# A two-layer transformer on one core: repeated-row loads kept apart from indirect transfers, a third buffer and products by tokens in the second layer's experts, a mask in 64-row halves

## The chip, the core and the metric

The kernel runs on one core of one Trainium2 chip. A core has five engines with an instruction stream each: PE (TensorE, matrix products, with the loads of its stationary operand shown apart as PEld), DVE (VectorE), ACT (ScalarE), POOL (GpSimd) and SP (SyncE, which here only issues DMAs). The metric is the device time of one execution in microseconds (us). Before the change it was 1859.01 us, the median of three runs (1850.46 to 1859.53).

## The reference

The input is 32 sequences of 256 tokens with 128 features, 8192 tokens in all. Two layers follow each other; layer normalisation comes ahead of each, and in a layer the attention and the mixture of experts read the same normalised input and both add to the residual:

```python
x = L0_attn_x
xn = _layernorm(x)
x = x + _L0_attn_ref(xn, ...) + _L0_ffn_ref(xn, ...)
xn = _layernorm(x)
x = x + _L1_attn_ref(xn, ...) + _L1_ffn_ref(xn, ...)
```

Layer 0's attention is causal softmax attention with 16 heads of 8 features (`scores = where(causal_mask, -1e12, q k^T / sqrt(8))`). Layer 0's experts are 16 gated networks 128-64-128 of which each token takes its best 2, weighted by the router's probabilities, and one shared network. Layer 1's attention is a delta rule: for each of 16 heads an 8x8 state goes through the tokens,

```python
state = state * (1 - beta * k k^T) + beta * v k^T
out_t = einsum('bhij,bhj->bhi', state, q_t)
```

and its output is normalised, gated and projected. Layer 1's experts are 4 usable networks `silu(x w1) * (x w3) @ w2` with 704 hidden features, again the best 2 for each token.

## The kernel before

The tokens are cut into 16 chunks of 512. Every stage of every chunk has a name, and a planner in Python (class `Plan`, filled in `table()`) writes one order of stages for each engine ahead of the launch: each stage gets a due time `t`, the stages that it comes after with a latency for each (a DMA's landing, a signal), and a cost for each engine. The planner plays this out and emits `ORDER` for each engine and `BANKS`, the PSUM banks that each PE stage takes from a ring of seven (R) and a single one (Y). On the chip the engines run these lists in order, and semaphores hold what isn't ready.

The stages, in the order of their first start:

- A (0 to about 115 us): load a chunk, normalise, route, transpose, store.
- Routing (DVE; `RA0` to `RC4`) and `SC`: POOL scatters token rows by indirect DMA (L1372) into `xs_dram`, sorted by expert.
- Layer 0's attention, two sequences a chunk. For each pair of heads `B1` forms the scores once for their maxima: products of 128 and 256 columns on two 64-row groups of PE (L919, L922), then a mask of -1e30 above the diagonal, added by a product with an identity over all 128 rows (L925), for each of the two PSUM banks; DVE takes the maxima (L1927). `BM` transposes them, `B2` forms the scores again (L945, L948), ACT exponentiates (L1539), POOL zeroes what lies above the diagonal (L1383), `BP` multiplies by the values.
- Layer 0's experts, 48 tiles of 512 rows: `FT0`, `FU0` and `FD0`. `FD0` (L906) is four products for a tile with the hidden activations of 128 tokens as the stationary operand, on 64 rows.
- Sums: `CG` gathers the experts' rows back by indirect DMA (L1351), `C1` to `C3` add, normalise and route for layer 1; `SC` 16 to 31 scatter again.
- Layer 1's experts, 38 tiles in two groups (23 and 15). `LF1` loads a tile and its expert's weights (SP, L1272 to L1282), into two buffers. `FT1` transposes, `FC1` makes six chunks of hidden features from products of 512 columns (L822 to L824), `FW` (L1065) multiplies each chunk down: `fd1` (128 hidden features by 128 outputs) is the stationary operand and 512 tokens move. ACT takes the sum out of bank Y (`FY1`, L1668) and PE turns it with four transposes (`FZ1`, L838) into rows by token, which ACT takes out (L1674) and stores.
- The delta rule, chunk by chunk between those tiles. `LK` (SP, L1249) loads `q_rows` by eight DMAs, in two halves of four: each repeats a head's row of q over eight partitions. `D2` and `DS` form the terms, DVE scans (L2028) and reads (L2038, which waits for `q_rows`), POOL sums (L1392). `D3e` projects by four times three products of 128 columns (L822 to L824 again).
- Final gathers `EG` (POOL, L1351), sums `E1` (L1753) and the store of the output.

SP's list holds the loads and `LK`. POOL's list holds the indirect transfers, the selects of the attention and the sums of the delta rule, so each of them stands behind the others. All DMAs share 16 DMA engines.

## Time and profile before

| what | value |
|---|---|
| median of three runs | 1859.01 us (1850.46 to 1859.53) |
| profiled execution: own time | 1851.7 us |
| its span | 1850.0 us |
| mean granted clock of TensorE | 0.887 of full speed |
| DMA moved | 354.43 MB, 192 GB/s on the mean |

The span is the stretch that the trace covers; the remaining 1.7 us of the execution's own time lie around it. The granted clock is 1.00 where PE is given 2.4 GHz and 0.50 where it is given 1.2 GHz; a value between is a mean over a stretch with both. The page divides the span into 40 slices of 46 us, and a digit gives the busy tenths of a slice. "Idle before" in brackets is how long an engine stood still ahead of an instruction and what let it go on; "remote" there means that no engine of this profile's named instructions did.

### The profile page before, as it was taken

The page shows a single profiled execution, that of the slowest core. Times are in us where ns is not written, and L with a number is a line of the kernel's source. Part 1 is how long each engine was busy: PE and PEld are TensorE (multiplying, and loading weights), DVE is VectorE, ACT ScalarE, POOL GpSimd, SP SyncE. Part 2 cuts the span into 40 slices and gives each one's busy share as a digit, 9 for nine tenths or more (in the row PEclk, how much of TensorE's full clock was granted, in tenths as well). Part 3 has the DMA queues.
Part 4 walks back from the last instruction along what each step waited for, and adds up shares of the span by engine and source line. Part 5 has one row for each costly group of instructions (what it writes and reads, how often), then busy time and mean ns, then how long its engine had stood idle before and what let it go on. Part 6 is the DMA issues. An engine that isn't in the chain of part 4 may idle for free. (4 is left out here: it accounts for less than half of the span.)

```text
span 1850.0 us, 29800 instructions
## 1 busy us (share of the span) xinstructions
PE 1513.0 (82%) x9766; PEld 944.9 (51%) x9766; DVE 1396.1 (75%) x2664; ACT 978.7 (53%) x1600; POOL 912.8 (49%) x973
## 2 busy tenths in 40 slices
PE   4965887898788988888866999879999889899731
PEld 3842444455455534444444666556666556566521
DVE  6877765577667867776777788758778779798796
ACT  4722564575555654454644456455655555456541
POOL 5247756625554364676785114741121555431386
PEclk9866988999889978888978999989999999999865
DMA  8856897988877655566447565666556675776342
GB/s 262 269 149 190 236 303 231 261 216 236 243 222 219 185 142 142 146 186 161 126 127 235 181 206 160 204 181 200 162 170 181 203 224 180 213 236 207 83 108 79
DMA packets 277945, 354.43 MB, mean 192 GB/s; under 512 B 32272, under 2 KB 204304, under 8 KB 272416
## 3 DMA queue, kind: packets, MB, share of 16 engines
q1 hardware_dynamic: 237600, 287.92, 55.1%
q0 software_dynamic: 17056, 33.66, 6.4%
q10 hardware_dynamic: 23136, 30.94, 4.8%
q8 instruction: 80, 1.31, 0.3%
q14 instruction: 73, 0.60, 0.1%
HBM read 197.48 MB, written 122.68 MB: 173 GB/s over the span
## 5 line engine op out<-in xcount | busy, mean ns | idle before, releaser
L1392 POOL TENSOR_TENSOR o_acc<-o_acc,read 128x512 f32<-128x512 f32 x112 | 145.8, 1302 | 379.4 <-DVE read L2038 378.2
L1372 POOL DMA_INDIRECT xs_dram<-sc_in,pos x256 | 262.3, 1024 | 108.0 <-issue 69.2
L1351 POOL DMA_INDIRECT gat<-ys_dram,pos x256 | 264.9, 1035 | 85.6 <-issue 58.1
L1927 DVE TENSOR_REDUCE row_max<-R 128x6 f32<-128x768 f32 x256 | 240.4, 952 | 86.0 <-PE R L925 57.6
L1383 POOL TENSOR_SCALAR_AFFINE_SELECT probs<-probs 128x512 f32<-128x512 f32 x256 | 169.2, 661 | 229.2 <-ACT probs L1539 223.6
L1539 ACT ACTIVATE probs<-R 128x768 f32<-128x768 f32 x256 | 205.4, 809 | 124.4 <-PE R L948 89.2
L1065 PE MATMUL Y<-hid,fd 128*128 128x512 f32 x456 | 242.1, 612 | 7.7 <-DVE hid L2076 7.5
L822 PE MATMUL R<-fhl,fw 128*128 128x512 f32 x418 | 229.6, 549 | 15.1 <-DVE fhl L2066 14.7
L2076 DVE TENSOR_TENSOR hid<-R,sil 128x512 f32<-128x512 f32 x228 | 156.1, 687 | 61.8 <-ACT sil L1658 43.2
L1658 ACT ACTIVATE sil<-R 128x512 f32<-128x512 f32 x190 | 112.8, 596 | 141.3 <-PE R L824 113.5
L2028 DVE TENSOR_TENSOR_SCAN state<-dw 128x512 f32<-128x512 f32 x128 | 168.1, 1314 | 10.9 <-ACT dw L1627 7.2
L2022 DVE TENSOR_TENSOR dw<-R,nb 128x1024 f32<-128x1024 f32 x128 | 154.8, 1215 | 20.6 <-PE R L1027 11.5
L824 PE MATMUL R<-fhl,fw 128*128 128x512 f32 x418 | 167.4, 400 | 0.0
L823 PE MATMUL R<-fhl,fw 128*128 128x512 f32 x418 | 166.9, 399 | 0.0
L1627 ACT ACTIVATE dw<-dw 128x510 f32<-128x510 f32 x128 | 80.1, 627 | 110.9 <-DVE dw L2022 97.3
L822 PEld LDWEIGHTS R<-fhl,fw 128*128 128x128 f32 x418 | 80.9, 194 | 84.1 <-issue 48.3
L925 PE MATMUL R<-causal,ident_b 128*128 128x256 bf16 x512 | 113.4, 308 | 0.0
L1335 POOL TENSOR_TENSOR rstd<-veps,mhalf 128x4 f32<-128x4 f32 x48 | 52.9, 1101 | 122.7 <-DVE veps L1726 115.8
L945 PE MATMUL R<-Q,K 51*128 51x256 bf16 x512 | 77.6, 302 | 43.5 <-ACT probs L1539 26.6
L823 PEld LDWEIGHTS R<-fhl,fw 128*128 128x128 f32 x418 | 81.1, 194 | 43.4 <-issue 32.9
L960 PE MATMUL Y<-probs,V 128*9 128x256 f32 x1024 | 96.2, 426 | 8.2 <-POOL probs L1383 8.2
L1065 PEld LDWEIGHTS Y<-hid,fd 128*128 128x128 f32 x456 | 79.4, 191 | 40.6 <-issue 17.8
(269 smaller groups left out, 3412.3 us busy)
## 6 DMA issues: line engine op xcount, KB each, us to landing
fw<-wf SPq DMA_DIRECT2D x38, 1408.0 KB
q_rows<-kq SPq DMA_DIRECT2D x128, 256.0 KB
fx<-xs_dram SPq DMA_DIRECT2D x86, 256.0 KB
xs_dram<-gat SPq DMA_DIRECT2D x24, 512.0 KB, 4.9
qk_dram<-qk_parts SPq DMA_DIRECT2D x32, 384.0 KB
Q<-qk_dram SPq DMA_DIRECT2D x64, 192.0 KB
K<-qk_dram SPq DMA_DIRECT2D x64, 192.0 KB
fw<-wf SPq DMA_DIRECT2D x96, 128.0 KB
```

Source lines behind the costliest of these rows:

```text
L822: pe.matmul(dst, weights[0], moving[0], start=start, stop=False)
L823: pe.matmul(dst, weights[1], moving[0], start=False, stop=False)
L824: return pe.matmul(dst, weights[0], moving[1], start=False, stop=stop)
L1065: pe.matmul(y[:, :], fd1[at, par, k, :], hid1[at, (FC1 * n + k) % 3, :], start=k == 0, stop=k == FC1 - 1).then_inc(f1_down.sem, 1)
L1351: pool.indirect_dma_start(gat[:, i % 2, 2 * t + a, :], None, ys_dram[l][g], bass.IndirectOffsetOnAxis(ap=pos[l][g][a][:, col:col + 1], axi ...
L1372: pool.indirect_dma_start(xs_dram[g], bass.IndirectOffsetOnAxis(ap=pos[l][g][a][:, col:col + 1], axis=0), sc_in[:, n % 2, t * P:(t + 1) * ...
L1383: pool.affine_select(out=diag, in_=diag, compare_op=ALU.is_ge, fill=0.0, base=0, pattern=[[0, 2], [0, 2], [1, P]], channel_multiplier=-1)\
L1539: act.activation(probs[:, (k // 2) % 2, c:c + 2, :], pair[:, :].rearrange("p (g c) -> p g c", g=2)[:, :, 0:3 * P], ACT.Exp, scale=SCORE_SC ...
L1927: dve.tensor_reduce(row_max[:, b, h2, :, :], pair[:, :].rearrange("p (g c t) -> p g c t", g=2, t=P)[:, :, 0:3, :], AX.X, ALU.max).then_inc ...
L2022: dve.tensor_tensor(dw[:, k % 2, :, :], kb[:, :].unsqueeze(1).to_broadcast([P, 2, C]), nb[:, :, :], ALU.mult).then_inc(kb.free, 1)
L2028: link(dve.tensor_tensor_scan(state[:, :], dw[:, k % 2, 0, :], dw[:, k % 2, 1, :], 0.0, ALU.mult, ALU.add))
L2076: dve.tensor_tensor(hid1[at, i % 3, :], bank[at, :], sil1[at, i % 2, :], ALU.mult)\
```

## The change

Five things change.

1. The mask of `B1`: four products on 64-row halves instead of two over 128 rows. For each half j of the rows, each of the two banks gets its product in its own row group; the second half adds only the columns that it can mask. Eight more small copies on DVE prepare the operands at the start (`KC`).
2. The planner places no `SC`, `CG` or `EG` on POOL in the 9 us after an `LK`, and where one comes first behind an `LK`, POOL waits for that half's rows to have landed. There are twelve such waits (ahead of scatters of chunks 23, 24, 26, 26, 29 and 31, and of gathers of chunks 0, 2, 4, 7, 10 and 10). `LK` itself does not wait for transfers that are under way.
3. Three buffers for `LF1` instead of two; its load waits for `FW` of three tiles back.
4. `FW` by tokens: four products of 128 columns each, with the hidden activations of 128 tokens as the stationary operand. The result lies by token at once, so `FY1` and `FZ1`'s transposes are dropped, and ACT takes bank Y out directly.
5. The planner's costs, latencies and due times are set anew. The first routing, the second scatter and the routing of layer 1 fall due earlier, the attention's halves 20.9 then 22.5 us apart instead of 22.0 then 18.7, the delta rule's chunks 37.8 us apart instead of 40.

The core of the diff:

```diff
+F1_BUFS = 3
...
+    APART, LANDED = ("SC", "CG", "EG"), 9.0
...
+                    apart = e == "POOL" and names[i][0] in self.APART
+                    if apart and now < landed:
+                        continue
...
+                        if names[i][0] == "LK":
+                            landed, repeated = now + self.LANDED, names[i][1:3]
+                            events.append((landed, 1, -1))
+                        elif apart and repeated:
+                            behind[names[i][:3]], repeated = repeated, None
...
-    stage(12, "KC", early=False, DVE=9.0)
+    stage(12, "KC", early=False, DVE=13.2)
...
-        return tb + (22.0 * j if j < fast else 22.0 * fast + 18.7 * (j - fast))
+        return tb + (20.9 * j if j < fast else 20.9 * fast + 22.5 * (j - fast))
...
-        d.append(max(t, d[-1] + 40.0) if d else max(t, b_end - 60))
+        d.append(max(t, d[-1] + 37.8) if d else max(t, b_end - 60))
...
-    scatter(0, 1, 164.2, 8.4)
+    scatter(0, 1, 110.5, 6.7)
...
-    route(1, 0, c_end[0] + 13.9)
-    scatter(1, 0, c_end[0] + 74.0, 9.3)
+    route(1, 0, c_end[0] + -30.6)
+    scatter(1, 0, c_end[0] + 69.5, 7.8)
...
-                    for bank in banks:
-                        ins = pe.matmul(bank[:, 0:3 * P].rearrange("p (c t) -> p c t", t=P)[:, 0:3:2, :], ident_b[:, :],
-                                        causal[:, :, :], start=False, stop=True, skip_group_check=True)
+                    for j in range(2):
+                        for g, bank in enumerate(banks):
+                            rows = slice(64 * g, 64 * g + 64)
+                            ins = pe.matmul(bank[:, 0:3 * P].rearrange("p (c t) -> p c t", t=P)[:, 0:3:2, 64 * j:],
+                                            ident_h[rows, j, :], causal_h[rows, j, :, 64 * j:], start=False, stop=j == 1,
+                                            skip_group_check=True)
...
-                    pe.matmul(y[:, :], fd1[at, par, k, :], hid1[at, (FC1 * n + k) % 3, :],
-                              start=k == 0, stop=k == FC1 - 1).then_inc(f1_down.sem, 1)
-                if kind == "FZ1":
-                    pe.wait_ge(*bank_of["y1", n].released())
-                    bank = take("R", ("z1", n))
-                    turn(bank, lambda t: fy1[:, t * P:(t + 1) * P]).then_inc(bank.full, 1)
+                    for t in range(TILES):
+                        ins = pe.matmul(y[:, t * P:(t + 1) * P], hid1[at, (FC1 * n + k) % 3, t * P:(t + 1) * P],
+                                        fd1[at, n % F1_BUFS, k, :], start=k == 0 and t == 0, stop=k == FC1 - 1,
+                                        skip_group_check=True)
+                    ins.then_inc(f1_down.sem, 1)
...
-                    if n >= 2:
-                        sp.wait_ge(*f1_down(n - 2))
+                    if n >= F1_BUFS:
+                        sp.wait_ge(*f1_down(n - F1_BUFS))
...
+                if (kind, n, k) in BEHIND:
+                    chunk, half = BEHIND[kind, n, k]
+                    pool.wait_ge(*rows_loaded(2 * chunk + half))
```

What moves on the engines is seen at three places.

POOL, end of layer 0's attention and the first delta-rule chunk. Before, scatters (L1372), gathers (L1351), selects (L1383) and sums (L1392) alternate:

```order
568 L1383 AFFINE_SELECT probs<-probs 128x2x256 [waits R4_free]
569 L1372 DMA xs_dram<-sc_in,pos_105 12288x128
570 L1392 TENSOR_TENSOR o_acc<-o_acc,read 128x512 [waits read_made]
571 L1383 AFFINE_SELECT probs<-probs 128x2x256 [waits R4_free]
572 L1351 DMA gat<-ys_dram,pos_102 128x128
573 L1372 DMA xs_dram<-sc_in,pos_104 12288x128
574 L1351 DMA gat<-ys_dram,pos_103 128x128
575 L1392 TENSOR_TENSOR o_acc<-o_acc,read 128x512 [waits read_added,read_made]
```

Now (scatters L1389, gathers L1365, selects L1400, sums L1409) the selects come in a run, and then, behind the wait for the rows, the transfers do:

```order
574 L1400 AFFINE_SELECT probs<-probs 128x2x256 [waits R0_free]
575 L1400 AFFINE_SELECT probs<-probs 128x2x256 [waits R2_free]
576 L1400 AFFINE_SELECT probs<-probs 128x2x256 [waits R0_free]
577 L1389 DMA xs_dram<-sc_in,pos_106 12288x128 [waits rows_loaded1]
578 L1365 DMA gat<-ys_dram,pos_104 128x128
579 L1389 DMA xs_dram<-sc_in,pos_107 12288x128
580 L1365 DMA gat<-ys_dram,pos_105 128x128
```

From row 577 to row 585 nine transfers now stand in a row ahead of the first sum.

PE, in layer 1's experts. Before, one product of 512 columns for each hidden chunk, and a tile's four transposes of `fy`:

```order
4398 L1065 MATMUL Y<-hid_187,fd_191 128x512 [waits R4_free]
4399 L1065 MATMUL Y<-hid_187,fd_191 128x512 [waits R2_free]
4400 L822 MATMUL R<-fhl_185,fw_190 128x512 [waits R2_free,R5_free]
4401 L823 MATMUL R<-fhl_185,fw_190 128x512
...
4406 L838 MATMUL R<-ident,fy_188 128x128 [waits R3_free,Y0_free]
4407 L838 MATMUL R<-ident,fy_188 128x128 x3
```

Now `FW` is four products (L1081) with operands exchanged:

```order
4598 L1081 MATMUL Y<-fd_192,hid_189 128x128 x3
4599 L834 MATMUL R<-fhl_187,fw_191 128x512 [waits R1_free]
4600 L835 MATMUL R<-fhl_187,fw_191 128x512
4601 L836 MATMUL R<-fhl_187,fw_191 128x512
4602 L1081 MATMUL Y<-fd_192,hid_189 128x128 [waits R5_free]
4603 L1081 MATMUL Y<-fd_192,hid_189 128x128 x3
```

The transposes of `fy` are gone from PE, and each product now waits for its hidden chunk on the first of four.

POOL, at the end of the program. Before, chunk 13's sums and scale (rows 814 to 816) stand ahead of the first gather of the second group (row 817), and chunk 14's sums (from row 823) among the gathers behind it:

```order
814 L1392 TENSOR_TENSOR o_acc<-o_acc,read 128x512 [waits read_made]
815 L1392 TENSOR_TENSOR o_acc<-o_acc,read 128x512 [waits read_added,read_made] x6
816 L1335 TENSOR_TENSOR rstd_129<-veps_126,mhalf 128x4 [waits var_made2]
817 L1351 DMA gat<-ys_dram,pos_106 128x128 [waits pos_made11,out_made,f1_saved1,f1_saved0]
818 L1351 DMA gat<-ys_dram,pos_107 128x128
...
822 L1351 DMA gat<-ys_dram,pos_107 128x128
823 L1392 TENSOR_TENSOR o_acc<-o_acc,read 128x512 [waits read_made]
```

Now six of chunk 14's seven sums (rows 840 and 841) stand ahead of it, it waits for a chunk's rows as well, and a second such wait (row 848) stands ahead of the last chunk's sums (from row 849):

```order
839 L1349 TENSOR_TENSOR rstd_131<-veps_128,mhalf 128x4 [waits var_made2]
840 L1409 TENSOR_TENSOR o_acc<-o_acc,read 128x512 [waits read_made]
841 L1409 TENSOR_TENSOR o_acc<-o_acc,read 128x512 [waits read_added,read_made] x5
842 L1365 DMA gat<-ys_dram,pos_108 128x128 [waits pos_made11,f1_saved1,out_made,f1_saved0,rows_loaded1]
843 L1365 DMA gat<-ys_dram,pos_109 128x128
...
847 L1349 TENSOR_TENSOR rstd_131<-veps_128,mhalf 128x4 [waits var_made2]
848 L1365 DMA gat<-ys_dram,pos_108 128x128 [waits rows_loaded1]
849 L1409 TENSOR_TENSOR o_acc<-o_acc,read 128x512 [waits read_made]
```

The group has 48 gathers in either order. Of them 6 stand behind the last chunk's scale before, and 27 now (rows 873 to 899).

## Rows read from the trace of the kernel before

**Rows 1.** The page: busy us, then PE's busy tenths in 40 slices.

```profile
PE 1513.0 (82%) x9766; PEld 944.9 (51%) x9766; DVE 1396.1 (75%) x2664; ACT 978.7 (53%) x1600; POOL 912.8 (49%) x973
PE   4965887898788988888866999879999889899731
```

**Rows 2.** Windows: length, busy us (count) by engine, granted clock, DMA share, GB/s.

```profile
1100.00:1150.00 50.00, 48.67 (x188) 32.09 (x187) 43.64 (x68) 30.50 (x47) 17.44 (x16) 1.00 0.54 168
1150.00:1200.00 50.00, 44.35 (x173) 29.05 (x172) 38.26 (x44) 21.40 (x36) 35.62 (x32) 0.93 0.68 203
1200.00:1250.00 50.00, 40.57 (x152) 26.43 (x151) 28.88 (x43) 28.89 (x41) 20.75 (x21) 0.90 0.64 189
1450.00:1500.00 50.00, 42.58 (x157) 27.39 (x157) 41.90 (x66) 20.42 (x34) 28.39 (x27) 0.93 0.59 185
1500.00:1550.00 50.00, 43.82 (x166) 28.81 (x165) 37.72 (x59) 26.41 (x42) 24.05 (x23) 0.93 0.71 207
1550.00:1600.00 50.00, 42.51 (x160) 27.78 (x159) 39.03 (x66) 25.65 (x41) 28.67 (x27) 0.93 0.77 232
```

**Rows 3.** SP's timeline (start, us, line, operation, count): row loads, two places.

```profile
1085.59 3.35 SPq L1249 DMA_DIRECT2D q_rows<-kq  x4
1145.06 9.83 SPq L1249 DMA_DIRECT2D q_rows<-kq  x8
```

**Rows 4.** Timelines of POOL, DVE, ACT, PE behind it ([idle before <-releaser]).

```profile
1144.35 1.54 POOL L1372 DMA_INDIRECT xs_dram<-sc_in,pos  x1 [0.20 <-issue]
1157.78 0.96 POOL L1372 DMA_INDIRECT xs_dram<-sc_in,pos  x1 [0.30 <-issue]
...
1160.84 0.69 DVE L2061 TENSOR_TENSOR x_res<-R,x_res 128x512 f32<-128x512 f32 x1 [6.92 <-remote]
1160.95 0.60 ACT L1658 ACTIVATE sil<-R 128x512 f32<-128x512 f32 x1 [6.37 <-remote]
1161.58 0.79 PE L1026 MATMUL R<-kh,pick 128*128 128x512 f32 x1 [4.31 <-DVE x_res L2061]
```

**Rows 5.** PE's timeline in attention: an experts' tile, then a mask.

```profile
407.36 0.71 PE L906 MATMUL R<-fw,hid 64*128 64x128 f32 x8
407.91 0.22 PE L919 MATMUL R<-K,Q 48*128 48x128 bf16 x2
407.97 0.27 PE L922 MATMUL R<-K,Q 48*128 48x256 bf16 x2
408.17 0.39 PE L925 MATMUL R<-causal,ident_b 128*128 128x256 bf16 x2
408.40 0.60 PE L838 MATMUL R<-ident,b_out 128*128 128x128 f32 x4
```

**Rows 6.** PE's timeline in layer 1's experts.

```profile
1000.74 0.40 PE L824 MATMUL R<-fhl,fw 128*128 128x512 f32 x1
1000.97 1.02 PE L1065 MATMUL Y<-hid,fd 128*128 128x512 f32 x2
1001.43 0.80 PE L822 MATMUL R<-fhl,fw 128*128 128x512 f32 x1
1002.07 0.40 PE L823 MATMUL R<-fhl,fw 128*128 128x512 f32 x1
```

**Rows 7.** PE's timeline: output projection of a delta-rule chunk.

```profile
1153.08 0.27 PE L824 MATMUL R<-w1l,ohl 128*128 128x128 f32 x1
1153.19 0.28 PE L822 MATMUL R<-w1h,ohl 128*128 128x128 f32 x1
```

**Rows 8.** PE's groups from 1000 to 1740 us: a layer-1 tile's transposes.

```profile
L838 PE MATMUL R<-ident,fy 128*128 128x128 f32 x148 | 24.0, 287 | 10.6 <-ACT fy L1668 10.2 <-issue 0.4
L838 PE MATMUL R<-ident,fx 128*128 128x128 f32 x144 | 22.3, 278 | 4.8 <-DMA fd<-in_L_ffn_w_dram 4.4 <-issue 0.4
```

**Rows 9.** Timelines of PE and POOL: last expert product, first final gather.

```profile
1738.56 1.12 PE L1065 MATMUL Y<-hid,fd 64*128 64x512 f32 x2 [0.87 <-DVE hid L2076]
...
1747.67 1.01 POOL L1351 DMA_INDIRECT gat<-ys_dram,pos  x1 [4.08 <-DMA ys_dram<-fz]
```

166 lines of the change are left out of this document (83 added, 83 removed).

## The prediction

> **What bounds the kernel now.** I read the page first. PE is busy 1513.0 us of the 1850.0 us span, DVE 1396.1, ACT and POOL about half [rows 1]. By PE's digits, layer 0's attention (slices 4 to 20) runs at 5 to 9 tenths, mostly 8, the step between the layers at 6, layer 1's experts (slices 23 to 38) at 7 to 9, and the last two slices at 3 and 1. So there are three regimes: an attention in which PE is only the longest of several chains, an expert stage bound by PE, and an end of over 100 us in which POOL and DVE finish.
>
> Windows of 50 us show where the PE-bound stage leaks [rows 2]. A quiet one (1100 to 1150) holds 48.67 us of PE work at a granted clock of 1.00. Five others hold 40.57 to 44.35, at 0.90 or 0.93. Idle in those five is 5.65 + 9.43 + 7.42 + 6.18 + 7.49 = 36.2 us; five quiet ones would have 5 x 1.33 = 6.7; so about 29 us of PE idleness are peculiar to them. Their clock is short by 0.07 + 0.10 + 0.07 + 0.07 + 0.07 = 0.38, times 50 us = 19 us of full-speed PE time: part of each window ran at 1.2 instead of 2.4 GHz, with PE standing still before. Together 48 us.
>
> What they share is shown by the queues. At 1085.59 four loads of repeated rows are issued alone and take SP 3.35 us, 0.84 each; from 1145.06 eight take 9.83, 1.23 each [rows 3]. Around the second, POOL sends scatters, the first at 1144.35, the last at 1157.78 [rows 4]. Then DVE, ACT and PE stop within 3 us of each other: DVE for 6.92 us until 1160.84 and ACT for 6.37 until 1160.95, both let go by "remote", no instruction of another engine, and PE for 4.31 us, released by DVE [rows 4]. So row loads and a burst of indirect transfers that overlap slow each other and hold three engines. I take that for the cause in all five windows: in the timelines each of them has both a row load and a burst, while 1100 to 1150, where the first of the two begins only near its end, is still full.
>
> **The change, part by part.** The sum is made against the profiled execution, 1851.7 us (span 1850.0 and 1.7 around it), which is 7.3 below the median of 1859.01.
>
> *Rows kept apart.* If every overlap goes, 48 us come back. Bounds: 48, and nothing, since an LK is not held from transfers under way; below nothing lies rival 1. I take 35: the clock does not rise with the first product, and some of these scatters would still be issued just ahead of an LK. What is late next is PE itself, at 48.67 of 50.
>
> *Waits and order on POOL.* Twelve waits are added. A wait lasts at most from the last issue of an LK to its landing. No row times that landing; bounds are nothing (POOL had other work) and a whole slowed LK, 9.83 us [rows 3]. Behind most of them stand only transfers, or sums that need the same rows anyway. At two places it matters: at the attention's end nine transfers in a row, each 0.96 + 0.30 = 1.26 us [rows 4], stand between the wait and the next sum, 11 us, where selects used to come between; and the tail. I take +6 for all twelve, with ends 0 and 3 x 9.83 = 29. The eight added copies at the start lie on DVE while the first chunks are loading; nothing, unless the first transposes wait for them.
>
> *The mask.* At full clock a pair's products of 128 and then 256 columns start at 407.91 and 407.97, the mask at 408.17, the next work at 408.40 [rows 5]. The first step gives 0.06 us for 128 columns in two row groups; 256 columns are then 0.12, but 0.20 pass before the mask begins, 0.08 more, where PE goes from products on halves to one over all rows, and the mask takes 0.23. Now the four products stay in the halves: 0.12 for j = 0, 0.06 for j = 1. From 407.97 that is 0.12 + 0.12 + 0.06 = 0.30 instead of 0.43; 0.13 saved. There are 16 chunks x 16 pairs = 256 of them: 33 us of PE. PE is at 6 to 9 tenths in that stage [rows 1] and between pairs it waits for maxima and exponentials, so only part is on the path. Ends 0 and 33; I take 17, one half.
>
> *FW by tokens.* Now one FW starts at 1000.97; the products of 512 columns behind it keep a pace of 0.23 (1000.74 to 1000.97), L823 starts at 1002.07, so L822 began in effect at 1001.84: 0.87 us [rows 6], in two passes of 0.43. A quarter of the columns is 0.107 a pass, eight passes a FW, each with its own stationary operand. Whether that operand's load hides behind the pass before is the question. Nearest rows: products of 128 columns with a new operand each follow at 0.11 us (1153.08, 1153.19) [rows 7], so the load itself needs no more than 0.11. If it hides, 8 x 0.112 = 0.90 a FW, +0.03, times 38 tiles x 6 = 228 FW is +6. If nothing hides, 8 x (0.107 + 0.107) = 1.71, +0.84, or +192. The product of layer 0's experts is the same form on 64 rows: eight passes from 407.36 to 407.91, 0.55 [rows 5]; read as four in each of two row groups that is 0.137 at most, 1.10 a FW, +52. I take the hidden value, because 512-column products with a new operand each keep their 0.23 [rows 6], and add 12 for the first of a FW's four loads, which can't begin before its hidden chunk is there (half of 228 x 0.107 = 24). Against that go the transposes of fy: 148 in this stretch and 152 in all, 0.11 each, 17 us, and PE's waits for them, 10.2 us [rows 8], of which I count 5, since something else will be waited for. 6 + 12 - 17 - 5 = -4; ends -21 and +170. ACT loses an evacuation a tile; it is at half load, so that is worth nothing.
>
> The Trainium skill, "TensorE: Matmul & The Clock Gate", section "The mechanism", says that a weight load overlaps a matmul in flight only when their row groups differ. Here all are on the same 128 rows, so by it nothing would hide and the sum would carry +170 in place of -4. The trace speaks against it for 512 columns: a load of 0.11 and a product of 0.213 would follow at 0.32, and they follow at 0.23 [rows 6]. For 128 columns no row of this kernel has passes as long as the load, so the rule keeps a chance as rival 2.
>
> *The third buffer.* PE's transposes of a tile waited 4.4 us in all for loads between 1000 and 1740 [rows 8]. The first tile's load has no buffer to wait for, so the change can't speed it. -4, ends -5 and 0.
>
> *The tail.* The last FW starts at 1738.56 and the first gather of the second group at 1747.67 [rows 9]; the execution ends at 1850. In those 102 us POOL sends 48 gathers, 48 x 1.26 = 60 us, and makes 14 sums of chunks 14 and 15, and waits for DVE between. Now six of the sums come ahead of the first gather, so that less of the delta rule is left after the experts' end, and 27 gathers form a run at the end. By the gathers alone the stretch would be 60 us, with two waits of up to 9.83 it would be 80, in place of 102; eight sums are still to be made between. E1 and the store follow the last gather as before. I take 8, since chunk 15's delta chain is still to be gone through in it; ends -30 and +10.
>
> Sum: -35 + 6 - 17 - 4 - 4 - 8 = -62. 1851.7 - 62 = 1789.7, so **1790 us**. New due times reorder everything; I have no row for it, and give it 20 us either way.
>
> **The rivals.**
>
> 1. *POOL's waits take the stalls' place.* Selects, sums and gathers queue behind a wait for rows, and ACT, which overwrites what the selects read, and PE behind it stand. For: POOL's list is one queue, and nine transfers in a row stand behind the first wait. Against: POOL is busy half of the span. Price: 29 instead of 6, and half of the 35 because LKs still meet transfers under way: 1790 + 23 + 17 = 1830. Range 1815 to 1848. Chance 0.2.
> 2. *Slower: loads of stationary operands not hidden.* For: layer 0's form may take up to 0.137 a pass [rows 5], and no row shows passes of 0.107 with a new operand each over all rows. Against: the pace of 0.23 [rows 6]. At 0.214 a pass the time is 1790 + 4 + 170 = 1964. In between, the time is 1784 + 228 x (8 x pass - 0.87), 1784 being the forecast without FW's +6: 1835 at 0.137, and 1868, the point from which it is slower, at 0.155. Chance 0.07.
> 3. *The mask's gain is given back.* DVE's maxima and ACT's exponentials set the attention's pace and PE only idles more, perhaps at the lower clock. For: PE below 9 tenths in most slices. 1790 + 17 = 1807. Chance 0.15.
> 4. *The change doesn't do what it says.* The overlap isn't the cause of the five stalls, or the order puts it elsewhere. For: the releaser is "remote", not named. 1790 + 35 = 1825. Chance 0.1.
>
> **How the numbers follow.** The forecast (1760 to 1815) has 0.45, rivals 1 to 4 have 0.2, 0.07, 0.15 and 0.1, and 0.03 is left for a tail or an order that costs what the rest gains. About 0.5%, 9 us, is what a measurement of this kernel can tell from no change: 1850 to 1868. Faster takes the forecast, rivals 3 and 4 and nearly all of rival 1: 0.83. Same, 0.06: the top of rival 1 and of 4. Slower, 0.11: rival 2, the 0.03, and 0.01 of rival 1. The range reaches up to 1848, the top of rival 1, and leaves out rival 2 above it. Down it reaches to 1745: the full 48 (-13), the full 33 (-16) and a tail shorter by another 16. That leaves out some 0.12 above and 0.08 below.
>
> **What would show it.** Right: windows in the expert stage all at 48 us and 1.00; no pauses let go by "remote" of over 3 us on DVE or ACT near row loads; the mask's four products within 0.18 us; FW near 0.9 to 0.95 us; the last FW 45 us or more earlier; 95 to 105 us from it to the end. Wrong: windows still at 0.93 with rows and transfers apart (rival 4); POOL idle for "rows" and selects late behind it (rival 1); passes of FW at 0.15 or more (rival 2); the last maximum of the attention as late as before (rival 3).

## The result and the profile after

The changed kernel takes 1840.1 us, the median of seven runs (1833.53 to 1845.29), against 1858.64 for the kernel before beside it: a ratio of 0.993, with a 95% interval of 0.9905 to 0.9955. A second measurement gave 0.9905 (0.9868 to 0.9941). It is faster by 0.7 to 1%, where 3.7% was forecast. The profiled execution took 1839.36 us, its span 1837.6.

The page, with PE's tenths and granted clock by slice:

```profile
span 1837.6 us, 33151 instructions
PE 1472.0 (80%) x11494; PEld 1078.1 (59%) x11494; DVE 1415.1 (77%) x2672; ACT 957.7 (52%) x1562; POOL 919.1 (50%) x973
PE   4864887888787898677865899999999999999820
PEclk9866898899878889778876899999999999999955
```

PE is busy 41 us less than in [rows 1], but the span is only 12.4 us shorter. Layer 1's experts (slices 23 to 37) now read 8 or 9 throughout; the attention (4 to 20) reads as before or a tenth lower in all but two slices. Over 150 to 900 us its granted clock is 0.85; it was 0.89 (the row of before stands under the mask's experiments):

```profile
150.00:900.00 750.00, 602.90 (x6484) 376.91 (x6487) 530.91 (x1120) 407.58 (x663) 426.92 (x511) 0.85 0.73 202
```

The six windows of [rows 2] again, first the one that was full and then the five that leaked (length, busy us and count by engine, granted clock, DMA share, GB/s):

```profile
1100.00:1150.00 50.00, 46.30 (x266) 38.43 (x265) 44.08 (x80) 29.67 (x45) 21.58 (x19) 0.97 0.59 178
1150.00:1200.00 50.00, 46.31 (x253) 37.59 (x253) 38.25 (x54) 27.62 (x44) 26.64 (x24) 0.97 0.71 209
1200.00:1250.00 50.00, 48.22 (x281) 39.97 (x280) 46.47 (x60) 28.98 (x46) 30.65 (x27) 1.00 0.68 204
1450.00:1500.00 50.00, 48.37 (x276) 39.36 (x275) 45.46 (x70) 29.96 (x47) 30.50 (x26) 1.00 0.61 194
1500.00:1550.00 50.00, 46.48 (x267) 38.30 (x267) 49.33 (x78) 28.78 (x45) 28.95 (x24) 1.00 0.77 230
1550.00:1600.00 50.00, 48.39 (x280) 40.09 (x279) 48.78 (x75) 27.14 (x42) 37.93 (x33) 1.00 0.79 245
```

The five are at 46 to 48 us of work and, but for one 0.97, at a clock of 1.00; the first, full before, now has 46.30 at 0.97. In the stage's waits, nothing on DVE or ACT is let go by "remote" any more.

To see where time went I cut each profile at four marks: the first maxima taken out of their transposition on ACT (the attention has begun), the splitting of the last maxima on DVE (called the last maximum below: 903.7 us before and 918.7 now; the last reduction itself starts 2 to 4 us earlier), the first FW and the last FW. "Start" is what lies ahead of the first mark, "between" reaches from the second to the third, "tail" from the fourth to the end. Each stretch is taken in windows of about 12.5 us. "Idle" is PE's, "clock" is its busy time times one less the granted clock, and "work" is what remains: PE's work at full speed. The three add up to the length.

| us | start | attention: length = idle + clock + work | between | experts: length = idle + clock + work | tail |
|---|---|---|---|---|---|
| before | 147.9 | 755.8 = 120.5 + 69.0 + 566.3 | 95.0 | 739.9 = 52.5 + 16.5 + 670.9 | 111.4 |
| changed | 151.8 | 766.9 = 150.8 + 90.0 + 526.0 | 111.4 | 704.4 = 28.8 + 3.0 + 672.6 | 103.1 |
| difference | +3.9 | +11.1 | +16.4 | -35.5 | -8.3 |

The expert stage and the tail gave 43.8 us, where 43 and 8 were forecast of them. The part ahead of the first FW took 31.4 back.

What happens ahead of the first load for layer 1's experts, in the changed kernel, on SP and then on POOL (L1389 scatters, L1365 gathers):

```profile
961.11 12.05 SPq L1263 DMA_DIRECT2D q_rows<-kq  x8
987.80 0.33 SPq L1233 DMA_DIRECT2D acc_dram<-x_acc  x1
1001.74 0.32 SPq L1286 DMA_DIRECT2D fx<-xs_dram  x1
...
977.35 1.02 POOL L1389 DMA_INDIRECT xs_dram<-sc_in,pos  x1 [0.20 <-issue]
999.35 0.98 POOL L1389 DMA_INDIRECT xs_dram<-sc_in,pos  x1 [0.30 <-issue]
```

Chunk 1's rows are issued from 961.11 on. Behind a scatter begun at 959.89 POOL sends no scatter or gather until 977.35, and then seventeen alternate. This is the second such run: the nine transfers that the prediction priced stand behind chunk 0's rows, from 928.96 to 940.45, and these behind chunk 1's. The load at 1001.74 had its first condition, the attention's last sum stored, at 987.80; it waited for the last scatter of its group, issued at 999.35. In the kernel before, that scatter came ahead of the stored sum, and the load followed the sum:

```profile
967.40 0.98 POOL L1372 DMA_INDIRECT xs_dram<-sc_in,pos  x1 [0.30 <-issue]
...
971.70 0.32 SPq L1219 DMA_DIRECT2D acc_dram<-x_acc  x1
974.73 0.32 SPq L1272 DMA_DIRECT2D fx<-xs_dram  x1
```

FW by tokens, and the end of the stage, on PE and POOL in the changed kernel:

```profile
1078.99 1.06 PE L1081 MATMUL Y<-fd,hid 128*128 128x128 f32 x8
1079.80 0.48 PE L834 MATMUL R<-fhl,fw 128*128 128x512 f32 x1
1080.12 0.39 PE L835 MATMUL R<-fhl,fw 128*128 128x512 f32 x1
...
1734.51 0.71 PE L1081 MATMUL Y<-fd,hid 64*128 64x128 f32 x4 [0.37 <-DVE hid L2093]
...
1743.98 1.01 POOL L1365 DMA_INDIRECT gat<-ys_dram,pos  x1 [0.16 <-issue]
```

By the same reading as [rows 6], L834 began in effect at 1080.12 - 0.23 = 1079.89: an FW takes 0.90 us, eight passes of 0.112, the hidden value. The granted clock from 1078 to 1081 us is 1.00. From the last FW to the end it is 103.1 us.

### The profile page after: what moved, and what is told of

It reads as the page before. It is cut to its first block, busy times and chain, and to the rows that moved or that the text cites. A ratio compares the mean times of both kernels' runs of the same rounds, so it can differ in the third digit from the quotient of the medians.

```text
span 1837.6 us, 33151 instructions
## 1 busy us (share of the span) xinstructions
PE 1472.0 (80%) x11494; PEld 1078.1 (59%) x11494; DVE 1415.1 (77%) x2672; ACT 957.7 (52%) x1562; POOL 919.1 (50%) x973
## 3 DMA queue, kind: packets, MB, share of 16 engines
q1 hardware_dynamic: 237600, 287.92, 54.8%
## 4 chain that ended last, share of the span: by engine, by line
PE 40%; DVE 22%; issue 11%; POOL 8%; ACT 8%; SPq 5%; another core or an unknown queue 3%; DMA 3%; ACTq 0%; DVEq 0%; POOLq 0%
PE Y L1081 6%; PE R L834 5%; PE R L836 5%; PE R L835 5%; DVE row_max L1944 4%; PE R L850 3%; DVE state L2045 3%; POOL xs_dram L1389 3%; POOL gat L1365 3%; PE Y L975 2%; PE R L910 2%; POOL o_acc L1409 2%; DVE dw L2039 2%; ACT probs L1556 2%
## 5 line engine op out<-in xcount | busy, mean ns | idle before, releaser
L1389 POOL DMA_INDIRECT xs_dram<-sc_in,pos x256 | 264.5, 1033 | 142.2 <-issue 61.3
L1365 POOL DMA_INDIRECT gat<-ys_dram,pos x256 | 269.5, 1053 | 92.8 <-issue 60.0
L1409 POOL TENSOR_TENSOR o_acc<-o_acc,read 128x512 f32<-128x512 f32 x112 | 146.3, 1306 | 307.6 <-DVE read L2055 306.3
L1400 POOL TENSOR_SCALAR_AFFINE_SELECT probs<-probs 128x512 f32<-128x512 f32 x256 | 169.8, 664 | 252.8 <-ACT probs L1556 248.7
L1081 PEld LDWEIGHTS Y<-fd,hid 128*128 128x128 f32 (+1 forms) x1824 | 232.5, 191 | 53.8 <-DVE hid L2093 19.4
L1081 PE MATMUL Y<-fd,hid 128*128 128x128 f32 (+1 forms) x1824 | 249.2, 279 | 15.0 <-DVE hid L2093 11.2
L834 PE MATMUL R<-fhl,fw 128*128 128x512 f32 x418 | 182.5, 437 | 2.9 <-DVE fhl L2083 2.7
L2045 DVE TENSOR_TENSOR_SCAN state<-dw 128x512 f32<-128x512 f32 x128 | 179.5, 1402 | 5.6 <-ACT dw L1644 4.2
L1675 ACT ACTIVATE sil<-R 128x512 f32<-128x512 f32 x190 | 112.5, 594 | 119.0 <-PE R L836 98.9
L836 PE MATMUL R<-fhl,fw 128*128 128x512 f32 x418 | 165.2, 395 | 0.0
L835 PE MATMUL R<-fhl,fw 128*128 128x512 f32 x418 | 164.7, 394 | 0.0
L1644 ACT ACTIVATE dw<-dw 128x510 f32<-128x510 f32 x128 | 79.9, 628 | 105.2 <-DVE dw L2039 97.8
L931 PE MATMUL R<-K,Q 48*128 48x128 bf16 x512 | 63.0, 241 | 71.1 <-DVE row_max L1944 32.6
L939 PE MATMUL R<-causal_h,ident_h 64*128 64x256 bf16 (+1 forms) x1024 | 97.1, 271 | 0.0
L2055 DVE TENSOR_TENSOR read<-q_rows,state 128x512 f32<-128x512 f32 x112 | 82.5, 737 | 18.4 <-issue 9.9
```

The lines of the kernel that those rows point to most:

```text
L834: pe.matmul(dst, weights[0], moving[0], start=start, stop=False)
L835: pe.matmul(dst, weights[1], moving[0], start=False, stop=False)
L836: return pe.matmul(dst, weights[0], moving[1], start=False, stop=stop)
L1081: ins = pe.matmul(y[:, t * P:(t + 1) * P], hid1[at, (FC1 * n + k) % 3, t * P:(t + 1) * P], fd1[at, n % F1_BUFS, k, :], start=k == 0 and t ...
L1365: pool.indirect_dma_start(gat[:, i % 2, 2 * t + a, :], None, ys_dram[l][g], bass.IndirectOffsetOnAxis(ap=pos[l][g][a][:, col:col + 1], axi ...
L1389: pool.indirect_dma_start(xs_dram[g], bass.IndirectOffsetOnAxis(ap=pos[l][g][a][:, col:col + 1], axis=0), sc_in[:, n % 2, t * P:(t + 1) * ...
```

## The experiments

A ratio is of a kernel's runs to those of the kernel before, taken on the same chip beside it; medians of the kernel before lay between 1852.7 and 1865.0 there, so ratios compare better than medians. All ratios, with 95% intervals:

| run | ratio | interval |
|---|---|---|
| changed, first and again (after_again) | 0.993, 0.9905 | 0.9905 to 0.9955, 0.9868 to 0.9941 |
| mask_only | 1.0067 | 1.0026 to 1.0108 |
| mask_twice | 1.0080 | 1.0049 to 1.0111 |
| apart_only | 1.0187 | 1.0123 to 1.0251 |
| buffers_only | 1.0027 | 0.9994 to 1.0060 |
| new_code_old_plan | 1.0080 | 1.0040 to 1.0119 |
| no_apart | 1.0054 | 1.0018 to 1.0090 |
| old_mask, old_mask_again | 0.9854, 0.9825 | 0.9806 to 0.9903, 0.9786 to 0.9864 |
| apart_late | 0.9977 | 0.9950 to 1.0004 |
| late_old_mask | 0.9945 | 0.9916 to 0.9975 |
| fw512 | 1.0010 | 0.9981 to 1.0039 |
| hybrid | 0.9804 | 0.9770 to 0.9838 |
| hybrid_halves | 0.9852 | 0.9819 to 0.9885 |
| hybrid_all | 0.9981 | 0.9952 to 1.0010 |
| hybrid_two_buffers | 0.9984 | 0.9959 to 1.0008 |
| hybrid_no_apart | 0.9969 | 0.9940 to 0.9999 |

Their stretches, where the text uses them:

| us | attention: length = idle + clock + work | between | experts: length = idle + clock + work | tail |
|---|---|---|---|---|
| mask_only | 767.0 = 142.1 + 88.8 + 536.1 | 94.6 | 742.5 = 54.8 + 16.1 + 671.6 | 111.9 |
| mask_twice | 768.3 = 104.9 + 43.6 + 619.8 | 97.4 | 740.5 = 52.3 + 16.6 + 671.6 | 111.4 |
| apart_only | 746.4 = 121.3 + 56.2 + 568.9 | 123.5 | 728.5 = 49.3 + 8.2 + 671.0 | 118.3 |
| buffers_only | 775.8 = 121.3 + 88.2 + 566.3 | 94.0 | 750.5 = 50.1 + 24.0 + 676.4 | 114.9 |
| new_code_old_plan | 762.7 = 146.3 + 77.4 + 539.1 | 124.4 | 706.2 = 37.2 + 11.0 + 658.0 | 123.5 |
| no_apart | 761.5 = 153.5 + 81.4 + 526.6 | 109.7 | 737.3 = 46.6 + 17.1 + 673.6 | 99.1 |
| old_mask | 767.1 = 127.1 + 82.4 + 557.6 | 113.1 | 705.4 = 28.7 + 4.3 + 672.4 | 102.8 |
| apart_late | 771.2 = 159.3 + 84.8 + 527.2 | 107.7 | 722.5 = 41.1 + 6.9 + 674.5 | 102.9 |
| fw512 | 767.5 = 155.7 + 81.2 + 530.6 | 111.9 | 719.5 = 29.9 + 9.0 + 680.5 | 107.9 |
| hybrid | 759.2 = 121.0 + 69.3 + 568.9 | 97.7 | 711.9 = 33.6 + 3.1 + 675.2 | 105.2 |
| hybrid_halves | 771.0 = 141.2 + 97.7 + 532.1 | 97.9 | 711.3 = 33.8 + 3.0 + 674.6 | 104.4 |
| hybrid_all | 763.8 = 120.0 + 75.8 + 567.9 | 124.3 | 712.8 = 34.4 + 12.1 + 666.3 | 104.3 |
| hybrid_two_buffers | 762.8 = 124.5 + 71.8 + 566.4 | 98.9 | 743.1 = 51.3 + 12.5 + 679.3 | 105.8 |
| hybrid_no_apart | 783.1 = 126.9 + 93.2 + 563.0 | 98.7 | 751.1 = 56.7 + 19.0 + 675.4 | 99.0 |

One caution: the attention runs in the order of before in the kernel before and in buffers_only, and its length differs by 20 us between the two profiles, most of it in the clock column. A difference of two attention lengths is no better than that; the work column, and to a few us the idle column, repeat. What a change of the attention is worth is therefore taken from the ratios, which come from several runs.

### The mask alone, and twice

mask_only puts the new mask on the kernel before, and leaves the order as it was:

```diff
-                    for bank in banks:
-                        ins = pe.matmul(bank[:, 0:3 * P]..., ident_b[:, :], causal[:, :, :], ...)
+                    for j in range(2):
+                        for g, bank in enumerate(banks):
+                            ins = pe.matmul(bank[:, 0:3 * P]...[:, 0:3:2, 64 * j:], ident_h[rows, j, :], causal_h[rows, j, :, 64 * j:], ...)
```

> The kernel before with the mask in 64-row halves and its eight copies alone; the order of all engines is that of before. Theory A (mask gains as forecast, half of 33 us on the path): 1842 us, last maximum of the attention some 15 us earlier than 903.7. Theory B (PE only idles more, the gain is given back): 1855 to 1862. Theory C (the mask is what made the attention end 16 us later): 1870 or more.

It is slower, 0.7%, between theories B and C. The mask does what it says; PE's timeline of mask_only:

```profile
404.78 0.23 PE L921 MATMUL R<-K,Q 48*128 48x128 bf16 x2
404.85 0.27 PE L924 MATMUL R<-K,Q 48*128 48x256 bf16 x2
404.96 0.33 PE L929 MATMUL R<-causal_h,ident_h 64*128 64x256 bf16 x4
405.22 0.62 PE L965 MATMUL Y<-probs,V 128*9 128x256 f32 x8
```

The step from the second product to the mask is 0.11 in place of 0.20 [rows 5], the mask's four products and the step to the next work take 0.26 and not 0.18, and the attention's work falls from 566.3 to 536.1: 30 us, where 33 were forecast. But idleness rose by 21.6 and the clock column by 19.8. The second experiment asks the same question from the other side: mask_twice is the kernel before with each mask product issued twice.

```diff
-                    for bank in banks:
+                    for bank in banks + banks:
```

> The kernel before with the mask's products issued twice (a masked score is then -2e30 and not -1e30; no maximum changes). That adds some 0.23 us x 256 = 59 us of PE work at full clock. Theory A (PE isn't what sets the attention's pace, it has slack and a clock that follows how busy it is): attention up to 15 us longer, PE's idleness in it down by 30 or more, the clock up. Theory B (PE's work is on the path, the mask in halves lost for another reason): 50 us longer or more.

PE got 53.5 us more work. Idleness fell by 15.6 (theory A said 30 or more) and the clock column by 25.4, so the attention of this profile is 12.5 us longer; the whole is 0.8%, some 15 us, longer. The windows from 150 to 900 us, one row of each kernel, show it at once. Before:

```profile
150.00:900.00 750.00, 630.48 (x6135) 352.05 (x6135) 525.00 (x1110) 420.92 (x682) 432.69 (x522) 0.89 0.74 204
```

mask_only:

```profile
150.00:900.00 750.00, 613.45 (x6544) 378.37 (x6546) 518.24 (x1096) 411.58 (x671) 425.41 (x511) 0.85 0.74 202
```

mask_twice:

```profile
150.00:900.00 750.00, 648.77 (x6518) 389.08 (x6522) 515.12 (x1094) 410.36 (x669) 422.86 (x508) 0.93 0.73 201
```

The granted clock goes with PE's work: 0.85, 0.89, 0.93. One such row alone wouldn't show it, since buffers_only, with order and mask of before, has 0.87. But the mean clock of the whole execution repeats: in mask_only's ten runs it is 0.872 to 0.885 (mean 0.879, the kernel before beside it 0.887), in mask_twice's ten 0.894 to 0.910 (mean 0.903, before 0.886). So PE's work is not most of what sets the attention's pace; about three quarters of the work added, and all of the work taken away, went into idleness and clock. That the small mask then costs 0.7% rather than nothing isn't explained by this; one place to look is that PE waits for the maxima more often in it (L921 waits 17.6 us for them, longest 10.1, where L919 waited 4.7); no run settles it.

The same comparison under the new plan is old_mask, and its repetition beside the changed kernel: the changed kernel with the mask of before, the order unchanged.

> The changed kernel with the mask of before (two products over all 128 rows, no added copies); its plan and all else stay. Theory A (the mask in halves is what the attention loses by, in the granted clock or in the chain): 1826 to 1834, clock over 150 to 900 us near 0.88 instead of 0.85, last maximum 8 to 12 us earlier than 918.7. Theory B (the mask in halves gains or does nothing here): 1840 to 1860.

> The changed kernel with the mask of before once more. Theory A (under the new plan the mask in halves gains nothing: less work for PE, as much more idleness and lower clock): the ratio of the changed kernel or up to 0.4% below it. Theory B (it gains): 0.5% or more above it.

> The changed kernel once more, beside its form with the old mask, so that both are held against the same runs of the kernel before: ratio 0.990 to 0.996.

0.9825 against 0.9905, taken side by side, and 0.9854 against 0.993 before that: without the new mask the changed kernel is 0.8% faster, more than theory A's 0.4%. In the profiles the attention is equally long with it and without (766.9 and 767.1; 31.6 us of work more, 23.7 of idleness and 7.6 of clock less), so the profile shows the gain given back and the timings show a little more than that. The signs that old_mask's theory A gave missed: the clock over 150 to 900 us is 0.86 and not 0.88, and the last maximum is 1 us earlier and not 8 to 12. The profiled execution of old_mask_again took 1841.88 us, the longest of its six (the others 1815.79 to 1832.08), so it doesn't show the difference either.

### The separation

apart_only is the kernel before with the planner's nine microseconds and the waits, and nothing else:

```diff
+    APART, LANDED = ("SC", "CG", "EG"), 9.0
...
+                if (kind, n, k) in BEHIND:
+                    chunk, half = BEHIND[kind, n, k]
+                    pool.wait_ge(*rows_loaded(2 * chunk + half))
```

> The kernel before with the indirect transfers kept apart from the repeated rows alone (9 us in the plan and the waits); all other numbers of the plan as before. Theory A (it gives the 35 us of the expert stage and takes back 10 to 15 where the scatter of the last chunk of the first group now comes late, ahead of the first expert load): 1835 us, last expert product 30 us after its start less than before, first load 10 to 15 later than 974.7. Theory B (the expert stage's gain comes from the buffer and the products instead): 1860 to 1870, five pauses of 3 us and more still there.

It is 1.9% slower, and neither theory forecast that. The profiled execution took 1860.25 us, the shortest of its runs (the next took 1880.79), so the profile shows only some 8 of the 35 us lost. On DVE no pause let go by "remote" remains in its expert stage (on ACT seven do, 18.7 us in all, 5.4 at most), and that stage is 11.4 us shorter, not 35. Between the last maximum and the first FW it loses 28.5, and 6.9 in the tail. no_apart takes the separation out of the changed kernel instead (`APART, LANDED = (), 9.0`):

> The changed kernel without the separation (no 9 us in the plan, no waits); its other numbers stay. Theory A (separation gives the expert stage's 35 us and costs 14 at its start): 1858 to 1864, first expert load 14 us earlier than 1001.7, pauses let go by remote back in the expert stage. Theory B (the gain is from the third buffer and the products): 1822 to 1828.

Theory A was right in size: 1.2 to 1.5% lost, the expert stage back to 737.3. The pauses are back too; of the stage's waits on DVE and ACT in no_apart (total us, times, longest):

```profile
DVE x_res L2078 <- remote: 9.1, 3, 5.5
DVE dw L2039 <- remote: 6.6, 3, 2.6
ACT sil L1675 <- remote: 21.0, 3, 9.5
```

and those in the kernel before:

```profile
DVE x_res L2061 <- remote: 20.8, 4, 6.9
DVE dw L2022 <- remote: 8.0, 1, 8.0
ACT sil L1658 <- remote: 18.0, 3, 7.8
ACT fy L1668 <- remote: 15.1, 2, 9.1
```

In the runs with the separation DVE has none, and ACT has none or a single one (2.7 us in after_again, 3.5 in hybrid_two_buffers below); only apart_only keeps the 18.7 us named above. So it is shown that row loads kept apart from indirect transfers rid the expert stage of its pauses; whether the planner's 9 us or the waits do it was not separated. They aren't the only cause of such pauses: in the kernel before ACT stands 9.04 us until 166.54, let go by "remote" too, and the first load of q_rows there is issued at 896.17. The first load was not 14 us earlier without the separation: between the marks it is 109.7 against 111.4.

What the prediction took as a second sign does not hold. The four loads of [rows 3] that "are issued alone" are the first half of a group of eight; with all of them in view, on SP in the kernel before:

```profile
1085.59 8.86 SPq L1249 DMA_DIRECT2D q_rows<-kq  x8
```

POOL sends no transfer from 1080 to 1100 us. So eight loads alone take SP 8.86 us, 1.11 each, and eight that meet scatters 9.83, 1.23 each: SP's time hardly tells the two apart, and the engines' pauses do.

apart_late keeps the separation, but only from the rows of chunk 2 on, and late_old_mask does that with the old mask as well:

```diff
-                        if names[i][0] == "LK":
+                        if names[i][0] == "LK" and names[i][1] >= 2:
```

> The changed kernel with the separation only from the rows of chunk 2 on, so that the scatters of the first group's last chunk aren't held at the attention's end. Theory A (they cost 10 to 15 us there): 1826 to 1830, first FW some 30 us after the attention's last sum instead of 43, expert stage still 705 us. Theory B (rows of chunks 0 and 1 meeting transfers cost as much as the wait): 1838 to 1845.

> Both of the two before this one together. If both theories A hold, 1815 to 1822; if only one does, 1826 to 1834; if none, 1840 and more.

Both theories A fell. apart_late is at 0.9977, 0.5 to 0.7% worse than the changed kernel and slower than theory B too; late_old_mask is at 0.9945, 0.9 to 1.2% worse than old_mask. The stretch between shrank by 3.7 us in apart_late, and the expert stage grew by 18, 12 of it idleness and 4 clock; no pause let go by "remote" is back in it, and why it grew stays open. With the scatters held, the attention's last sum comes 68.4 us after its last maximum and the first load waits for the scatters; with them among the selects (apart_late, no_apart), it comes 73.5 and 76.6 after it, and the load waits for the sum. Under the new due times the first load comes nearly as late either way.

### The plan's numbers

new_code_old_plan has all of the changed code with the planner's numbers of before:

```diff
-    soon, stored, later = 4.4, 6.5, 6.0
+    soon, later = 4.4, 6.0
...
-        return tb + (20.9 * j if j < fast else 20.9 * fast + 22.5 * (j - fast))
+        return tb + (22.0 * j if j < fast else 22.0 * fast + 18.7 * (j - fast))
...
-        d.append(max(t, d[-1] + 37.8) if d else max(t, b_end - 60))
+        d.append(max(t, d[-1] + 40.0) if d else max(t, b_end - 60))
```

> All of the changed code (mask, separation, third buffer, products by tokens) with the old due times, costs and latencies of the planner. Theory A (the new due times made the attention end 16 us later): 1820 to 1828, last maximum at or before 903.7, expert stage as short as in the changed kernel. Theory B (the code of the change, not its numbers, cost the 16 us): 1838 to 1845.

Neither: 0.8% slower than before. The old numbers lose 13 between the marks (124.4 against 111.4) and 20 in the tail (123.5 against 103.1). So the new numbers, which I had no row for and gave zero, are worth 1.5% or a little more with the rest of the change. I take it that they arrange the program around the separation; all of them were put back at once, so which of them do it isn't shown here.

### Products by tokens and the third buffer

fw512 goes back to products of 512 columns, ACT's copy and the four transposes in the changed kernel:

```diff
-                    for t in range(TILES):
-                        ins = pe.matmul(y[:, t * P:(t + 1) * P], hid1[...], fd1[...], ...)
+                    pe.matmul(y[:, :], fd1[...], hid1[...], ...)
+                if kind == "FZ1":
...
+                    turn(bank, lambda t: fy1[:, t * P:(t + 1) * P]).then_inc(bank.full, 1)
```

> The changed kernel with FW as before: products of 512 columns, ACT's copy and four transposes a tile. Theory A (products by tokens save 0.4 us of transposes and waits a tile and lose a little in each FW, forecast 4 us): 1840 to 1848, expert stage 705 to 712. Theory B (loads are partly exposed and products by tokens cost): 1825 to 1835. Theory C (they are worth more than forecast): 1855 and more.

1.0010 against 0.993 and 0.9905: by tokens is worth 0.8 to 1%, 15 to 20 us. The expert stage has 15.1 of them (719.5 against 704.4): 7.9 are PE's work, 6 its clock and 1.1 idleness. Theory C, and more than forecast.

To find what the pieces are worth where nothing else stands against them, I put together a hybrid: the changed kernel with the old mask, the plan's numbers of before up to layer 1's experts and of after from there on (`experts1`, `delta`, `sums1`), and the separation from the rows of chunk 2 on.

> The changed kernel with the mask of before, the plan's numbers of before up to layer 1's experts and of after from there on, and the separation from the rows of chunk 2 on. If the attention's length and the start of layer 1's experts go with the plan's numbers and the mask, and the expert stage and the tail with the rest: attention 750 to 756, first FW at 1000 to 1005, expert stage 705 to 722, tail 103: 1815 to 1830. If the old numbers only paid at the attention's end for what the new ones pay elsewhere: 1838 to 1850.

It came out within a few us of its first theory: 0.9804, a median of 1821.08, the lowest ratio here, though old_mask_again, the changed kernel without the new mask, has an interval that overlaps with it (0.9825). Three variants take one thing from it: hybrid_two_buffers (`F1_BUFS = 2`), hybrid_no_apart (`APART = ()`) and hybrid_all (the separation from the rows of chunk 0 on); a fourth, hybrid_halves, puts the new mask in.

> The hybrid with two buffers for layer 1's experts instead of three. Forecast term: 4 us, 1825. If loads now come late more often, because the stage runs without its pauses: 1830 to 1845, and PE's waits for loads of experts' weights of 10 us and more.

> The hybrid without any separation (no 9 us, no waits), three buffers kept. Theory A (the third buffer only pays where the pauses are gone): expert stage 735 to 742, pauses let go by remote of 15 us and more on DVE, 1843 to 1852. Theory B (the third buffer gives the 31 us by itself): 1820 to 1828.

> The kernel before with three buffers for layer 1's experts alone, FW and its transposes as before. Theory A (it only pays with the separation): 1850 to 1858, the expert stage 735 to 742. Theory B (it pays by itself): 1822 to 1835. The forecast's term was 4 us.

> The hybrid with the separation from the rows of chunk 0 on. Theory A (with the old due times it holds the scatters that the first expert load waits for): first FW 15 to 25 us later than 1003, 1832 to 1845. Theory B (the new due times alone made the 16 us): 1821 to 1825.

> The hybrid of before with the mask in halves, nothing else changed. Theory A (the halves take work from PE that wasn't on the path, and PE idles longer at a lower clock): 1822 to 1836, PE's work in the attention 30 us less, idleness and clock losses 30 or more up. Theory B (they gain half of their 33 us here): 1803 to 1810.

Without the third buffer 0.9984, without the separation 0.9969, with both 0.9804. The third buffer on the kernel before: 1.0027. In the hybrid, taking out either loses 1.7 to 1.8%, nearly all of its gain. The hybrid with neither wasn't run, so that each alone is worth nothing is shown for the buffer on the kernel before, and otherwise argued from the hybrid's ratios near 1. The stage's window of hybrid:

```profile
1003.00:1714.90 711.90, 678.32 (x3929) 563.64 (x3927) 608.42 (x906) 393.12 (x618) 273.44 (x234) 1.00 0.64 196
```

of hybrid_two_buffers:

```profile
1004.50:1747.60 743.10, 691.83 (x3937) 572.96 (x3935) 615.17 (x907) 398.28 (x623) 277.41 (x235) 0.98 0.62 190
```

and of hybrid_no_apart (this profile took 1874.39 us, the longest of its ten runs; their median is 1860.53):

```profile
1022.50:1773.60 751.10, 694.40 (x3930) 576.43 (x3928) 604.04 (x907) 393.35 (x619) 257.74 (x229) 0.97 0.61 186
```

Of the three, only the one with both has the clock at 1.00 through the stage. With two buffers there is one pause let go by "remote", 3.5 us on ACT, but PE is idle 51.3 us instead of 33.6 all the same. It waits 6.6 us for loads of the experts' weights, not the 10 and more that I named; its longest waits are for DVE's hidden chunk (22.2 us in all, 5.6 the longest), where DVE in turn waited for ACT's squares (6.51 three times). The planner also lays another order for two buffers, and I did not tell the order's part from the load's, so how the third buffer helps stays open.

hybrid_all answers the question of the first load: under the old numbers the separation at chunks 0 and 1 costs 26.6 us between the marks (124.3 against 97.7) and the whole 28 (1849.23 against 1821.08). Its last scatter of the group on POOL, and its first load on SP:

```profile
996.91 1.01 POOL L1384 DMA_INDIRECT xs_dram<-sc_in,pos  x1 [0.20 <-issue]
...
1003.97 0.85 SPq L1281 DMA_DIRECT2D fx<-xs_dram  x1
```

and the same two of hybrid:

```profile
967.68 0.99 POOL L1384 DMA_INDIRECT xs_dram<-sc_in,pos  x1 [0.30 <-issue]
...
976.90 0.32 SPq L1281 DMA_DIRECT2D fx<-xs_dram  x1
```

hybrid_halves: work 36.8 less, idleness 20.2 and clock 28.4 more, 0.9852 against 0.9804. The intervals overlap, but of the pairs with and without the new mask (the kernel before, the changed kernel, apart_late and this one) each has the same sign.

## Why the prediction was wrong

It forecast 1790 and a gain of 62 us of the profiled execution's 1851.7; 12 came (1839.36), or 18.5 between the medians of seven runs. The range, 1745 to 1848, holds the result, and it is faster, but by a fifth to three tenths of what was forecast. Of the 50 us that these two profiles lack, some 32 are in the start and the attention, where the mask was to gain 17 and 15 were lost, 10 in the stretch between, and 7.5 in the expert stage. Step by step:

- **Rows kept apart, -35; the third buffer, -4; FW, -4.** Their sum, 43, was near: the stage is 35.5 shorter, the five windows are nearly full, the pauses are gone. How I shared it out was wrong. I gave the separation all that the windows leaked (48, with a clock part of 19 that is 16 when PE's busy time and not the windows' length is taken), and costed the buffer by PE's 4.4 us of waits for loads [rows 8]. In the hybrid either one taken out costs 31 us or more of the stage, and the buffer on the kernel before gains nothing, so the two don't add up. Why the buffer is worth more than PE's waits for loads, 4.4 us here and 6.6 in hybrid_two_buffers, the runs don't show. And the support that I read from SP's queue (0.84 against 1.23 us a load) came from half of a group.
- **FW.** The pass is 0.112 and FW 0.90, as taken, and loads hide behind passes over the same 128 rows. With the rule of the Trainium skill as the prediction weighed it ("TensorE: Matmul & The Clock Gate", "The mechanism") the trace of this kernel does not agree: no overlap would be 0.214, and the rows show 0.112. The same section names a second case, a load to the background weight buffer, that the prediction left out; no run here shows which buffer a load went to. The term was too small: fw512 makes it 15 in the stage, not 4. Of the terms in it, the 12 us for exposed first loads don't show (idleness is 1.1 less and not more), and the clock, 6 us, had none.
- **The mask, -17: the step that failed.** The products got shorter by about what the rows said (30 of 33 us). I halved it because PE was at 8 tenths, as if half of the work were on the path. None of it came back as time. mask_only, old_mask and hybrid_halves show idleness and clock take it all, and mask_twice shows most of the same with the sign turned: a quarter of the added work came out as time. This is rival 3, to which I gave 0.15; and the timings have it 0.3 to 0.8% worse than rival 3's zero. The 11 us by which the attention itself is longer are within what two profiles of one order differ by.
- **Waits and order on POOL, +6: the other step that failed.** The stretch between the attention's last maximum and the first FW grew by 16.4. The kind of place was the one named, transfers in a row behind a wait at the attention's end, but I priced the nine behind chunk 0's rows, 11 us; what holds the first load are the seventeen behind chunk 1's, 22 us from 977.35 to 999.35. hybrid_all shows the price under the old numbers: 27, near the upper end of 29. Under the new numbers holding them costs that stretch 2 to 4 only: apart_late and no_apart, which don't, need 107.7 and 109.7, where before and hybrid, under the old ones, need 95.0 and 97.7. So 10 to 15 of the 16 come with the new due times. Rival 1 had the mechanism and the price, but not that the due times would pay for it in another way.
- **The order's new numbers, zero.** No row could show them, and I gave them 20 either way in a range but nothing in the sum. new_code_old_plan: they are worth 28 us to this change by the ratios. In the two profiles they win 13 between the marks and 20 in the tail, and 10 are lost in the other stretches.
- **The tail, -8.** 111.4 to 103.1, as forecast from the new order of gathers and sums; that the value chosen between -30 and +10 was met to the microsecond is luck. The order comes with the new numbers: in apart_only the separation makes the tail 7 longer, in new_code_old_plan all of the code under the old numbers 12 longer, and hybrid, which has the new ones from layer 1's experts on, needs 105.2.

Of the signs named in advance, the pauses, FW's length and the tail came out right, and the windows nearly (46 to 48 us, two of six at 0.97). The mask's four products take 0.26 us in the row shown, with the step to the next work, and not 0.18. The last maximum is 15 us later, the sign of rival 3. The last FW is 4 us earlier and not 45, and the first is 31 later.

## What to carry to other kernels

A shorter product gains only where the engine's own work ends last: before costing it by half its length, ask what the stage does when that work is doubled, since one such run shows the slack that a busy share of 8 tenths hides. Where two resources stall one stage (here transfers that collide, and the buffers of the next loads), curing either alone may show nothing; try both together before dropping one. And a wait that clears a stall is paid where its queue holds something that a later stage's first load needs: here 27 us under the old due times, avoided by not applying it to the first two chunks. Under the new due times leaving it off there gained nothing (apart_late, 0.9977 against 0.993), so such a wait is weighed together with the order around it. And a row of a timeline can be the first part of a longer group: widen the window to the whole group before comparing two of them.

## What the runs showed of the hardware

- In the attention the granted clock went with PE's work in the same stretch: 0.85 with the shorter mask, 0.89 before (0.87 in a second profile of the same order), 0.93 with the mask doubled. Doubling it added 53.5 us of work and made the execution some 15 us longer.
- Where loads of repeated rows meet a burst of indirect transfers, DVE and ACT stand for 2 to 9 us in the expert stage of the kernel before, up to 10.7 in hybrid_no_apart, released by no engine that the profile names, and PE stands behind them. Eight row loads take SP 8.86 us with no transfer of POOL beside them, 9.83 where scatters are being sent, and 12.05 in the changed kernel's 961.11 row, behind a run of scatters. What it is that the engines wait for there, the profile doesn't say; I didn't find out.
- f32 products of 128 columns with a new stationary operand each keep 0.112 us a pass over all 128 rows, two passes a product, at a granted clock of 1.00 (the changed kernel from 1078.99 on).
